# Token attention with transposed second scores and 128-column values, and other slots for the text norms

## What was changed

- The second half of the softmax now starts from scores that are computed a second time, transposed (keys on partitions, queries along the row), so the exponential's output is already the left operand of the value product. The transposes, the copy of the turned probabilities and the exponential's row sum are gone.
- A row maximum varies along the row of a transposed score. It is therefore put into the operands: the keys get two rows of ones, and the queries get the negated maximum in two parts (rounded and remainder) by an identity product and four 128-column products that accumulate in one bank; ScalarE copies the result to q_shift. This happens once per head.
- Units go by head and then by tile. First scores of a whole head come ahead of its turned scores; they use one bank, those of the next image's first head come in the last slots of the turn before.
- Both score products contract over all 128 rows with keys that GpSimd has masked to one head's strip (k_strips); before, they contracted over 24 rows.
- A column of ones stands behind each head's values, so the row sum is column 64 of the 128 output columns. The output is scaled once per head, 4 tiles at a time, not once per unit.
- The next image's turn, keys, queries and values are spread over slots 4 to 13 (and slot 0 for the second half of the values).
- The text layer's steps move by a slot or two; a norm's subtraction and multiplication are two operations over all four sequences, where there were four of one; the down projection runs by j and waits for each quarter of the activation; its residual and statistics stand ahead of the image's statistics.

Parts left out below declare buffers and semaphores, build the masks and constants, put the ones into the values, project the next image through one bank, and queue the image's preparation on ScalarE.

```diff
...
-        AT_NORM1, AT_TURN1, AT_PROJECT = 1, 2, 3
-        AT_SCORES = [4, 5, 6, 7]
-        AT_TURN = [5, 6, 7, 8]
-        AT_VALUES = [6, 7, 8, 9]
-        AT_CTX_TURN, AT_OUT, AT_NORM2, AT_TURN2, AT_UP, AT_DOWN = 10, 11, 12, 15, 16, 17
+        AT_NORM1, AT_TURN1, AT_PROJECT = 2, 3, 4
+        AT_SCORES = [5, 6, 7, 8]
+        AT_TURN = [6, 7, 8, 9]
+        AT_VALUES = [7, 8, 9, 10]
+        AT_CTX_TURN, AT_OUT, AT_NORM2, AT_TURN2, AT_UP, AT_DOWN = 11, 11, 14, 16, 16, 17
...
-        BANK_XT, BANK_Q, BANK_K, BANK_V = 0, 1, 0, 2
-        BANK_S, BANK_T, BANK_O = 0, 2, 3
+        BANK_S, BANK_ST, BANK_PRE, BANK_O = 0, 1, 2, 3
+        ROW_MAX = 3 * DQ
+        AT_VB, AT_X, AT_K, AT_Q, AT_QT, AT_VA = 0, 4, 6, 8, 12, 13
+        S_FIRST = {0: 0, 1: 2, 2: 3, 4: 4, 5: 6, 6: 7, 8: 8, 9: 10, 10: 11, 13: 13, 14: 15}
+        S_SECOND = {0: 1, 4: 5, 8: 9, 12: 12, 13: 14}
...
+            def key_strip(b, a, first=False):
+
+                pool.wait_ge(S["k_ready"], nth(b, 1, 1))
+                if not first:
+                    pool.wait_ge(S["turned_full"], nth(b, UNITS, 4 * a + 4 - UNITS))
+                pool.tensor_tensor(k_strips[:, a, :], kT[:, :].bitcast(F32), strip[:, a:a + 1].broadcast_to([P, TOK]), ALU.mult).then_inc(S["k_strip"], 1)
+
...
+            def first_loop_turn(l, last=False):
                 add_bias(pool, bo_r, l)
+                if not last:
+                    key_strip(l + 1, 0)
+                    key_strip(l + 1, 1)
                 rstd_txt(l, 2)
                 add_bias(pool, b2_r, l)
+                if not last:
+                    key_strip(l + 1, 2)
 
                 pool.wait_ge(S["e_high"], nth(l, 1, 1))
                 experts = bass.ds(2 * l, 2)
                 pool.tensor_tensor(w1_l[:, experts, :], w1_raw[:, :, :], w1_h[:, experts, :].bitcast(F32), ALU.subtract).then_inc(S["e_split"], 1)
+                if not last:
+                    key_strip(l + 1, 3)
+                rstd_txt(l, 3)
...
+            def tok_scores(b, u, first=False):
+                a, i = divmod(u, 4)
+                if i == 0:
+                    pe.wait_ge(S["k_strip"], nth(b, 4, a + 1))
+                    if a == 0:
+                        pe.wait_ge(S["q_ready"], nth(b, 1, 1))
+                    if not first:
+                        pe.wait_ge(S["q_shifted"], nth(b, 4, a))
+                else:
+                    pe.wait_ge(S["max_ready"], nth(b, UNITS, u))
+                pe.matmul(ps[:, BANK_S, :], qT[:, i * P:(i + 1) * P], k_strips[:, a, :], start=True, stop=True).then_inc(S["score_full"], 1)
+
+            def tok_shift_queries(b, a):
+
+                pe.wait_ge(S["nmax_split"], nth(b, 4, a + 1))
+                pe.matmul(ps[:, BANK_S, :], ident_r[:, :], qT[:, :], start=True, stop=False, skip_group_check=True)
+                for i in range(TT):
+                    mm = pe.matmul(ps[:, BANK_S, i * P:(i + 1) * P], nmax_cols[:, i, :], ident_r[:, :],
+                                   start=False, stop=True, skip_group_check=True)
+                mm.then_inc(S["shift_full"], 1)
+
+            def tok_turned_scores(b, n):
+                a, j = divmod(n, 4)
+                if j == 0:
+                    pe.wait_ge(S["q_shifted"], nth(b, 4, a + 1))
+                if n >= 1:
+                    pe.wait_ge(S["prob_ready"], nth(b, UNITS, n))
+                pe.matmul(ps[:, BANK_ST, :], k_strips[:, a, j * P:(j + 1) * P], q_shift[:, a % 2, :], start=True, stop=True).then_inc(S["turned_full"], 1)
+
+            def tok_values(b, n):
+
+                a, j = divmod(n, 4)
                 pe.wait_ge(S["prob_ready"], nth(b, UNITS, n + 1))
+                if j == 0:
+                    pe.wait_ge(S["out_done"], nth(b, 4, a + 1))
                 if n == 0:
                     pe.wait_ge(S["va_ready"], nth(b, 1, 1))
+                if n == 4:
                     pe.wait_ge(S["vb_ready"], nth(b, 1, 1))
-                else:
-                    pe.wait_ge(S["probT_ready"], nth(b, UNITS, n))
-                for j in range(TT):
-                    mm = transpose(ps[:, BANK_T, j * P:(j + 1) * P], prob[:, n % 2, j * P:(j + 1) * P], P)
-                mm.then_inc(S["probT_full"], 1)
-
-            def tok_values(b, n):
-
...
-                pe.wait_ge(S["tx_g"], nth(l, KT, KT))
                 pe.wait_ge(S["w2_loaded"], nth(l, 16, 16))
-                for b in range(BATCH):
-                    for j in range(KT):
+                for j in range(KT):
+                    pe.wait_ge(S["tx_g"], nth(l, KT, j + 1))
+                    for b in range(BATCH):
                         mm = pe.matmul(ps[0:TXT, BANK_TY, b * D:(b + 1) * D], gact[:, j, b * TXT:(b + 1) * TXT],
-                                       w_2[:, j, :], start=(j == 0), stop=(j == KT - 1))
+                                       w_2[:, j, :], start=(j == 0 and b == 0), stop=(j == KT - 1), skip_group_check=True)
                 mm.then_inc(S["tx_f2"], 1)
...
             def first_loop_turn(t, last=False):
 
-                tok_project_v(t)
+                def scores(u):
+                    if u is not None and u < 12:
+                        tok_scores(t, u + 4)
+                    elif u is not None and not last:
+                        tok_scores(t + 1, u - 12)
+
                 for n in range(UNITS + 2):
                     if n < UNITS:
-                        tok_scores(t, n)
+                        tok_turned_scores(t, n)
+                    if n % 4 == 3 and (n < UNITS - 1 or not last):
+                        if n < UNITS - 1:
+                            tok_shift_queries(t, n // 4 + 1)
+                        else:
+                            tok_shift_queries(t + 1, 0)
+                    scores(S_FIRST.get(n))
+                    if n == AT_VB:
+                        tok_project_v(t, 1)
                     if n == AT_TURN1:
                         txt_turn_norm(t, 1)
                     if n == AT_PROJECT:
...
                     if n == AT_CTX_TURN:
                         txt_turn_ctx(t)
-                    if n == AT_OUT:
-                        txt_out(t)
-                    if n == UNITS and not last:
-                        tok_turn_x(t + 1)
                     if n == AT_TURN2:
                         txt_turn_norm(t, 2)
                     if 1 <= n <= UNITS:
-                        tok_turn(t, n - 1)
-                    if n == UNITS + 1 and not last:
-                        tok_project_qk(t + 1)
-                    if n >= 2:
-                        tok_values(t, n - 2)
+                        tok_values(t, n - 1)
+                    if n == AT_OUT:
+                        txt_out(t)
+                    if not last:
+                        if n == AT_X:
+                            tok_turn_x(t + 1)
+                        if n == AT_K:
+                            tok_project_k(t + 1)
+                        if n == AT_Q:
+                            tok_project_q(t + 1)
+                        if n == AT_VA:
+                            tok_project_v(t + 1, 0)
                     if n in AT_TURN:
                         txt_turn_probs(t, AT_TURN.index(n), 1)
                     if n == AT_UP:
                         txt_up(t)
                     if n == AT_DOWN:
                         txt_down(t)
+                    scores(S_SECOND.get(n))
...
+            tok_project_k(0)
+            tok_project_q(0)
+            tok_project_v(0, 0)
+            for i in range(TT):
+                tok_scores(0, i, first=True)
+            tok_shift_queries(0, 0)
...
-            def tok_out(b, n):
-                i, a = divmod(n, 4)
+            def tok_keys(b, first=False):
+
+                dve.wait_ge(S["k_high"], nth(b, 1, 1))
+                if not first:
+                    dve.wait_ge(S["k_strip"], nth(b, 4, 0))
+                dve.scalar_tensor_tensor(kT[:, :], k_high[:, :].bitcast(F32), low_rows[:, 1:2], ps[:, BANK_PRE, :],
+                                         ALU.mult, ALU.add).then_inc(S["k_ready"], 1)
+
+            def tok_queries(b, first=False):
+
+                dve.wait_ge(S["q_high"], nth(b, 1, 1))
+                if not first:
+                    dve.wait_ge(S["shift_full"], nth(b, 4, 0))
+                dve.scalar_tensor_tensor(qT[:, :], q_high[:, :].bitcast(F32), low_rows[:, 0:1], ps[:, BANK_PRE, :],
+                                         ALU.mult, ALU.add).then_inc(S["q_ready"], 1)
+
+            def tok_max(b, u):
+                a, i = divmod(u, 4)
+                dve.wait_ge(S["score_full"], nth(b, UNITS, u + 1))
+                dve.tensor_reduce(nmax[:, u:u + 1], ps[:, BANK_S, :], AX.X, ALU.max, negate=True).then_inc(S["max_ready"], 1)
+                if i == TT - 1:
+                    col = 32 * a + ROW_MAX
+                    dve.drain()
+                    dve.tensor_copy(nmax_cols[:, :, col:col + 1], nmax[:, 4 * a:4 * a + 4].unsqueeze(2))
+                    dve.drain()
```

(120 more changed lines are left out.)

107 lines of the change are left out of this document (58 added, 49 removed).

## The program it belongs to

```python
def _attn(q, k, v, scale):
    scores = jnp.einsum('bld,bmd->blm', q, k) / scale      # q, k: 512 x 8, v: 512 x 64
    w = jax.nn.softmax(scores, axis=-1)
    return jnp.einsum('blm,bmd->bld', w, v)
ecg_out = attn(ecg w4, pcg w5, pcg w6) + alpha * attn(ecg w1, ecg w2, ecg w3)
pcg_out = attn(pcg w10, ecg w11, ecg w12) + gamma * attn(pcg w7, pcg w8, pcg w9)
# text, per layer
h = layer_norm(x, ln1_g[l], ln1_b[l])
...
x = x + ctx @ Wo[l] + bo[l]
h2 = layer_norm(x, ln2_g[l], ln2_b[l])
x = x + jax.nn.gelu(h2 @ W1[l] + b1[l], approximate=False) @ W2[l] + b2[l]
```

## Baseline

| what | value |
|---|---|
| median of 3 runs | 794.72 us (790.83 to 795.57) |
| the profiled execution | 788.0 us, span 786.3 us |
| TensorE matmul busy | 694.3 us (88%) |
| VectorE busy | 507.1 us (64%) |
| ScalarE busy | 414.9 us (53%) |
| GpSimd busy | 109.6 us (14%) |
| granted TensorE clock, mean | 0.935 |
| first and last exponential of the token attention | 24.3 and 265.7 us |

### Its profile

How to read it: one execution, slowest core, us unless ns; L and a number is a source line. 1 busy time by engine, 2 the same in 40 slices (tenths; PEclk the granted TensorE clock), 3 DMA queues, 4 the chain that set the end, 5 groups by cost and what they waited for, 6 DMA issues and landing times.

```text
span 786.3 us, 13580 instructions
## 1 busy us (share of the span) xinstructions
PE 694.3 (88%) x4371; PEld 540.9 (69%) x4371; DVE 507.1 (64%) x1160; ACT 414.9 (53%) x867; POOL 109.6 (14%) x151
## 2 busy tenths in 40 slices
PE   2998898899889867998798499669999999999997
PEld 1677677778768735774576267337788888888896
DVE  3566576666586555544565756556467877877786
ACT  1455555645565462126113245525477777878775
POOL 5102202200210310102111800360100000000000
PEclk9999999989999987999599789969989999999999
DMA  3200200200060000000000000000023111112110
GB/s 83 69 2 5 68 9 3 67 10 3 13 196 2 1 0 1 2 1 0 0 0 8 1 0 2 0 0 0 0 74 106 54 54 53 53 42 54 28 35 9
DMA packets 25586, 21.83 MB, mean 28 GB/s; under 512 B 3766, under 2 KB 19516, under 8 KB 25551
## 3 DMA queue, kind: packets, MB, share of 16 engines
q1 hardware_dynamic: 25423, 21.23, 9.2%
q0 software_dynamic: 128, 0.16, 0.1%
HBM read 19.94 MB, written 1.28 MB: 27 GB/s over the span
## 4 chain that ended last, share of the span: by engine, by line
PE 57%; issue 26%; DVE 6%; POOL 4%; ACT 3%; POOLq 2%; DVEq 2%; SPq 1%; ACTq 0%; DMA 0%
PE ps L1027 13%; PE ps L1036 12%; PE ps L597 4%; PE ps L930 4%; PE ps L959 4%; PE ps L835 3%; PE ps L852 2%; POOL ssr L580 2%; PE ps L830 2%; PE ps L818 2%; PE ps L646 2%; PE ps L871 1%; PE ps L866 1%; PE ps L608 1%; PE ps L890 1%
## 5 line engine op out<-in xcount | busy, mean ns | idle before, releaser
L1730 ACT ACTIVATE hid<-ps,vcol_f 128x512 f32<-128x512 f32 (+1 forms) x160 | 107.2, 675 | 43.4 <-PE ps L1027 43.3
L1479 DVE TENSOR_TENSOR hid_l<-hid,hid_h 128x512 fp32r<-128x512 f32 (+1 forms) x160 | 103.3, 648 | 35.9 <-ACT hid_h L1732 32.6
L1732 ACT ACTIVATE hid_h<-ps,vcol_f 128x512 fp32r<-128x512 f32 (+1 forms) x120 | 80.6, 672 | 0.0
L646 PE MATMUL ps<-v_tok,probT 128*128 128x128 f32 x512 | 70.9, 283 | 5.0 <-DVE intra L1099 4.4
L1531 ACT ACTIVATE prob<-ps,nmax 128x512 f32<-128x512 f32 x64 | 44.0, 687 | 59.2 <-DVE nmax L1087 56.9
L646 PEld LDWEIGHTS ps<-v_tok,probT 128*128 128x128 f32 x512 | 65.3, 199 | 8.3 <-issue 8.1
L1027 PE MATMUL ps<-y_h,w_h 128*128 (+2 forms) x160 | 61.4, 384 | 0.0
L1027 PE MATMUL ps<-y_l,w_h 128*128 (+2 forms) x160 | 61.2, 382 | 0.0
L1027 PE MATMUL ps<-y_h,w_l 128*128 (+2 forms) x160 | 61.1, 382 | 0.0
L1036 PE MATMUL ps<-hid_h,w_l 128*128 128x512 f32 (+1 forms) x160 | 59.6, 373 | 0.0
L1036 PE MATMUL ps<-hid_l,w_h 128*128 128x512 f32 (+1 forms) x160 | 59.6, 372 | 0.0
(11 more groups left out here) (263 smaller groups left out, 1456.7 us busy)
## 6 DMA issues: line engine op xcount, KB each, us to landing
gate_b<-gimg_d SPq DMA_DIRECT2D x32, 256.0 KB, 3.2
w<-in_L_txt_W SPq DMA_DIRECT2D x8, 256.0 KB, 2.8
w_raw<-in_L_ffn_W SPq DMA_DIRECT2D x8, 256.0 KB, 3.7
w_e<-in_L_ffn_W SPq DMA_DIRECT2D x8, 256.0 KB, 4.4
gate_b<-gtxt_d SPq DMA_DIRECT2D x8, 154.0 KB, 2.9
x_in<-in_x SPq DMA_DIRECT2D x4, 256.0 KB, 3.8
out<-seq SPq DMA_DIRECT2D x4, 256.0 KB
w_k<-in_L_txt_Wk SPq DMA_DIRECT2D x4, 64.0 KB, 1.9
```

Of the source, the lines that this page charges most:

```text
L646: mm = pe.matmul(ps[:, BANK_O, 0:2 * CH], probT[:, n % 2, j * P:(j + 1) * P], v_tok[:, j, a // 2 * 2 * CH:(a // 2 + 1) * 2 * CH], start=(j ...
L1479: dve.tensor_tensor(hid_l[:, e % 2, f, 0:width], hid[:, n % 4, 0:width], hid_h[:, e % 2, f, 0:width].bitcast(F32), ALU.subtract).then_inc( ...
L1730: op = act.activation(hid[:, n % 4, 0:width], ps[:, n % 4, 0:width], ACT.Gelu_apprx_tanh, bias=bias)
L1732: op = act.activation(hid_h[:, e % 2, f, 0:width], ps[:, n % 4, 0:width], ACT.Gelu_apprx_tanh, bias=bias)
```

## Measured

Change in run time: +3.5%.

The changed kernel takes 819.69 us (median of 4 runs, 816.83 to 824.92), the kernel before 793.62 us in the same comparison: ratio 1.035, interval 1.030 to 1.041. It is slower, and the time lies outside the forecast range.

What follows compares the result with a forecast made beforehand. The prediction took TensorE as the limit in the token and text stage. 14 us less work plus 12 us less idle time minus 8 us for the single bank, about 18 us off 794.7 us, gave 777 us, range 758 to 794 us.

Steps and rivals of the forecast that it cites:

- 14 us less work on TensorE: Token and text stage: transposes dropped, second score product added; a unit falls from 1.8 to 1.6 us, over 64 units.
- 12 us less idle time: Token and text stage: 12 us back of TensorE's 17.4 us unoccupied, by next-batch work inside the turn and a copy-free softmax.
- 8 us more for the single score bank: First scores: five times a turn one waits for the 0.69 us reduction just before, perhaps 0.4 us each.
- Two readings of the profile before: Token and text stage: TensorE busy 91 to 96% of each stretch, VectorE and ScalarE near two thirds or below.
- The bubbles that I meant to win back: TensorE's idle gaps: 1.71 us before a turn's first transposes, 1.09 us for VectorE's output in a light slot.
- The text slots: The text norms' extra slots in the stage: worth little more than the bubbles already counted.

Runs made afterwards that it cites:

- The queue moves that fit the kernel before: Kernel before with next image's load between weight loads, text scores ahead of text values, shift ahead of masked keys, experts' weights copy in slot 15: 790.77 us, ratio 0.999.

## Afterwards

### Why the prediction was wrong

The forecast was 777 us: 14 us less work on TensorE, 12 us less idle time, 8 us more for the single score bank. The measured time was 819.7 us against 793.6 us. Two readings of the profile before were a little off, without weight in the sum: TensorE was busy 90 to 96% of the stretches, not 91 to 96%, and VectorE up to 72%, more than two thirds.

- **Main cause: the single bank.** A first score waited for the maximum of the one before it, since both used one bank. I counted five such waits a turn at 0.4 us each, 8 us in all. The step that failed is that price. The count was right: the changed kernel has 21 of these waits in the stage, but they sum to 23.7 us, 1.13 us each. Three at the turns' starts take 3.1 to 3.4 us, since the maximum stands in VectorE's fixed queue behind the text layer's residual and the statistics; four of 1.3 to 1.6 us stand behind masked text keys and a head's output; the other 14 take 0.59 us. So the price was too low even for the short ones, and with the queue in good order a wait still took 0.90 us on average (below).
- **What shows it.** In the changed kernel a second bank gave back 18.4 us, and a shorter reduction (16 columns, 0.17 us instead of 0.69), with the bank and all slots kept, 17.9 us. The statistics put back ahead of the text residual alone cut the longest wait from 3.4 to 1.7 us, and the kernel took 810.3 us. In the repaired kernel (two banks, the statistics ahead of the text residual, a new start, five moves in the queues) putting the single bank back took it from 770.9 to 797.1 us, 26.3 us; 21 waits for maxima came back, 18.8 us. Both runs on the bank also move the slots in which the next image is prepared, since the banks have to be shared otherwise; the wait that points to these slots, the one for the next image's queries, changed by 2.6 us, and no run moves the slots alone.
- **Idle time was to fall by 12 us.** It rose from 20.4 to 51.4 us in the stage. The bubbles that I meant to win back were exchanged for couplings between TensorE and VectorE, and even the repaired kernel has 20.1 us of idle time: no run of the new structure won these 12 us.
- **The start was not in the sum.** The first exponential moved from 24.3 to 33.0 us, since four first scores and maxima of 1.58 us each and the setup now follow each other. Reordering it alone moved it by 0.8 us only; with two banks it came at 29.5 us.
- **A wait can cost more than its length.** Behind the wait of 3.42 us the granted clock fell from 1.00 to 0.68 in the next 5.4 us, that is to the 1.2 GHz level for most of it, and one group of values took 1.91 us, where a later one took 1.10 us. Such stretches are in the kernel before as well, behind its own 1.7 us waits; what matters is their sum. TensorE was busy for 228.6 us in the changed kernel with work that took 208.9 us in the repaired one. My estimate from the grants: 0.95 over 280 us is 28 us at the lower level, 0.99 over 229 us is 5 us, and half of the difference, about 12 us, is the clock's part of these 19.7 us. Instructions that stand alone also show their whole latency (0.39 to 0.50 us for a product whose followers in a row start 0.23 us apart), which may be the rest.
- **Right: the saving on TensorE.** At the full clock, full-row fp32r score products do start 0.23 to 0.35 us apart instead of 0.43. Once little waited, the stage's busy time was 21.7 us under that of the kernel before; by the same estimate about 5 us of it is the clock (0.99 against 0.97), which leaves some 16 us where I had 14 us. The queue moves that fit the kernel before gave it no measurable difference (790.8 us, 0.994 to 1.004 of before).
- **The text slots** I held for worth little. With the old slots back the changed kernel took 836.0 us, 16.3 us more; with the new slots on the kernel before it took 810.3 us, 17 us more: a slot has no value of its own, only one against what its engine's queue holds there.
- **The sum of the loss.** Of the 33.9 us between the two profiled executions about 29 us lie in this stage: idle time rose by 31 us where I had 4 us less (12 less for bubbles, 8 more for the bank), and busy time fell by 2 us where I had 14 us. The other 5 us lie in the linear attention's stage behind it, whose code did not change; it took 296 to 302 us in the profiled executions of all these kernels, at a granted clock of 0.85 to 0.87. What sets it was not tried, so a difference of a few us between two kernels need not come from the stage that was edited.

### What to carry to other kernels

When engines run fixed queues, a buffer that one engine may refill only after another has read it costs the read, the hand-over and all that stands ahead of the read in the reader's queue. Here that was 0.9 to 1.1 us a wait for a reduction of 0.69 us. Before cutting a double buffer to one, write down what stands in the reader's queue at each handover, and ask what the clock does behind each longer wait of TensorE, since it can be lower there (0.68 behind 3.42 us here). A change that removes work but comes out slower can still be right: here idle time told which part to repair, and the repaired kernel is 2.8% faster than the one before.

### What the runs showed of the hardware

- A VectorE cast of 4 elements a row took 1.30 us instead of 0.17 us while a GpSimd subtraction of 128x1024 ran, and ended with it (148.39 and 148.36 us); the next VectorE instruction, two SBUF inputs, took 0.92 us and ended with GpSimd's next one (149.38 and 149.36 us). The Trainium skill, page "SBUF — State Buffer", section "Who interferes with whom", says that VectorE shares a port pair with GpSimd, that casts in a two-port mode and operations with two SBUF inputs contend for it, and that whoever issues second is fully blocked for the whole instruction. The trace agrees, even for 4 elements: both instructions ended 0.02 to 0.03 us behind GpSimd's. In which mode the cast ran, no run here shows.
- The granted clock does not follow from the length of the last wait. In the changed kernel a wait of 1.72 us that ended at 150.7 us was followed by a stretch (153 to 156 us) granted 0.50; the same wait ended at 222.2 us in another turn, and TensorE was granted 1.00 until 228 us. The new text slots on the kernel before added 5 us of idle time and 14 us of busy time with nearly the same products, the stage's grant falling from 0.97 to 0.90.
